# Causal attention with row maxima of two heads at a time from four product terms, unmasked scores, and a triangle zeroed on GpSimd

### What is the reference?

```python
# product keys: tokens 2 x 2048, 8 heads, 32 x 32 sub-keys, best 4 of each half
s0 = jnp.einsum('bshq,kq->bshk', l2norm(q[..., :32]), l2norm(sub_key0))
s1 = jnp.einsum('bshq,kq->bshk', l2norm(q[..., 32:]), l2norm(sub_key1))
ts0, ti0 = jax.lax.top_k(s0, 4)
ts1, ti1 = jax.lax.top_k(s1, 4)
w = jax.nn.softmax(top_k(ts0[..., :, None] + ts1[..., None, :], 16))
eh = jax.nn.gelu(jnp.einsum('bshkd,bsd->bshk', expert_down[idx], x), approximate=False)
out = jnp.einsum('bshko,bshk->bso', expert_up[idx], eh * w)
...
# attention: batch 2, 2048 positions, 16 heads of 16
Q, K = _rope_pair(x @ Wq + bq, x @ Wk + bk)
scores = jnp.einsum('bhqd,bhkd->bhqk', Q, K)
scores = jnp.where(causal, -jnp.inf, scores)
attn = jax.nn.softmax(scores / jnp.sqrt(jnp.float32(HEAD_DIM)), axis=-1)
ctx = jnp.einsum('bhqk,bhkd->bhqd', attn, V)
return ctx.reshape(b, n, d) @ Wo + bo
```

### What does the change do?

Product keys: ACT copies the raw scores out of PSUM, POOL scales them, and DVE's scaling goes; POOL adds heads 4 to 7 onto heads 0 to 3 before PE sums, which now takes 4 matmuls instead of 8.

```diff
+HPAIRS = HPG // 2
+MTERMS = 4
+MHALF = MTERMS * HD
+TERM_AT = ([n * HD for n in range(TERMS)],
+           [MHALF + n * HD for n in range(MTERMS)] + [32 + n * HD for n in range(TERMS - MTERMS)])
+SHIFT_AT = (TERMS * HD, 0)
+ROWS_OF = (TERMS * HD + 1, P)
...
-                            for x in range(PK_HEADS):
+                            for x in range(PK_HEADS // 2):
                                 last = nc.tensor.matmul(turned[:, e, t * P:(t + 1) * P], prod[:, t, x, e * P:(e + 1) * P], ident[:],
-                                                        start=x == 0, stop=x == PK_HEADS - 1)
+                                                        start=x == 0, stop=x == PK_HEADS // 2 - 1)
...
+                def raw(k, slot):
+                    act.wait_ge(sc_ok, k + 1)
+                    if not isinstance(k, int) or k > 1:
+                        act.wait_ge(search, (k - 2) * PER_K + 3)
+                        act.wait_ge(scaled, k - 1)
+                    nc.scalar.activation(s_[:, slot], pS[:], ACT.Copy).then_inc(s_ok, 1)
                 def exps(k, slot):
-                    act.wait_ge(s_ok, k + 2)
-                    if not isinstance(k, int) or k > 1:
-                        act.wait_ge(prod_ok, k * 2 - 2)
-                    nc.scalar.activation(ex[:, slot], s_[:, slot], ACT.Exp).then_inc(ex_ok, 1)
+                    act.wait_ge(scaled, k + 1)
+                    nc.scalar.activation(ex[:, slot], ex[:, slot], ACT.Exp).then_inc(ex_ok, 1)
...
                 def step(n, b, i, final):
+                    if not (final and i == 3):
+                        exps(n + 1, (i + 1) % 2)
+                    if not (final and i >= 2):
+                        raw(n + 2, i % 2)
                     if i % 2 == 0 and not final:
                         queries(b + 2 + i // 2, i // 2)
...
+                def scale(k, b, h, slot):
+                    pool.wait_ge(s_ok, k + 2)
+                    pool.wait_ge(inv_ok, b * 2 + 3)
+                    if not isinstance(k, int) or k > 1:
+                        pool.wait_ge(prod_ok, k * 2 - 2)
+                    nc.gpsimd.tensor_tensor(ex[:, slot].rearrange("p t (a k) -> p (t a) k", k=NKEY),
+                                            s_[:, slot].rearrange("p t (a k) -> p (t a) k", k=NKEY),
+                                            inv[:, h, slot * 2 * SETS:(slot + 1) * 2 * SETS].unsqueeze(2).broadcast_to((P, 2 * SETS, NKEY)),
+                                            ALU.mult).then_inc(scaled, 1)
...
+                        if not (final and i == 3):
+                            scale(k + 1, b + (i + 1) // 2, (i + 1) // 2 % 2, (i + 1) % 2)
...
+                            nc.gpsimd.tensor_tensor(prod[:, t, 0:PK_HEADS // 2], prod[:, t, 0:PK_HEADS // 2],
+                                                    prod[:, t, PK_HEADS // 2:], ALU.add).then_inc(multiplied, 1)
+                            pool.wait_ge(multiplied, (k * 2 + t) * 2 + 2)
                             clipped = prod[:, t, 0, PK_EXP - 1:]
                             nc.gpsimd.tensor_tensor(clipped, clipped, last_w[:, slot, t], ALU.add).then_inc(prod_ok, 1)
+                scale(0, 0, 0, 0)
...
-                def scale(k, b, h, slot):
-                    dve.wait_ge(sc_ok, k + 1)
-                    dve.wait_ge(inv_ok, b * 2 + 3)
-                    if not isinstance(k, int) or k > 1:
-                        dve.wait_ge(ex_ok, k - 1)
-                    nc.vector.tensor_tensor(s_[:, slot].rearrange("p t (a k) -> p (t a) k", k=NKEY),
-                                            pS[:].rearrange("p t (a k) -> p (t a) k", k=NKEY),
-                                            inv[:, h, slot * 2 * SETS:(slot + 1) * 2 * SETS].unsqueeze(2).broadcast_to((P, 2 * SETS, NKEY)),
-                                            ALU.mult).then_inc(s_ok, 1)
```

```diff
         self.rowsT, self.v_pad = rowsT, v_pad
-        self.q = sb("q", [P, 2, HPG, SEQ], BF16)
-        self.k = sb("k", [P, 2, HPG, SEQ], BF16)
+        self.q = sb("q", [P, 2, 2, HPAIRS, SEQ], BF16)
...
+    def load_constants(self, sp, inp, wo):
+        for t, src in ((self.masks, inp["c_masks"]), (wo, inp["Wo"]), (self.bo, inp["bo"].broadcast_to((P, D)))):
+            sp.dma_start(t[:], src).then_inc(self.w_ok, 16)
+    def moves(self, g, s):
+        out = []
+        for n in range(TERMS):
+            for t, parts, dst in ((0, PARTS_Q, self.q), (1, PARTS_K, self.k)):
+                src = self.rowsT[t, parts[n], bass.ds(g * HPG * HD, HPG * HD), :].rearrange("(r a d) s -> a d r s", a=2, d=HD)
+                for odd in range(2):
+                    at = TERM_AT[odd][n]
+                    out.append((dst[at:at + HD, s, odd], src[odd]))
+        out.append((self.v[:, s], self.v_pad[bass.ds(g, 1), :, :, :].rearrange("a p t c -> p (a t) c")))
+        return out
     def load(self, sp, g, s):
-        for t, parts, dst in ((0, PARTS_Q, self.q), (1, PARTS_K, self.k)):
-            for n, part in enumerate(parts):
-                src = self.rowsT[t, part, bass.ds(g * HPG * HD, HPG * HD), :].rearrange("(h d) s -> d h s", d=HD)
-                sp.dma_start(dst[n * HD:(n + 1) * HD, s], src).then_inc(self.g_in[s], 16)
-        sp.dma_start(self.v[:, s], self.v_pad[bass.ds(g, 1), :, :, :].rearrange("a p t c -> p (a t) c")).then_inc(self.g_in[s], 16)
...
 def attention_units(qt):
...
     for qs in range(SUB):
         for ch in range(qt + 1):
             width = min(BLK, P * (4 * qt + qs + 1) - BLK * ch)
-            n = 1 << (BLK // width).bit_length() - 1
-            units += [(qs, ch, width, range(h, h + n)) for h in range(0, HPG, n)]
+            units += [(qs, ch, width, (0, 1))] if 2 * width <= BLK else [(qs, ch, width, (r,)) for r in range(HPAIRS)]
     return units
...
+    def arrange(self):
...
+            options = []
+            for j, at in list(negated.items())[:1]:
+                options.append((max(pe, at, bank_at[banks(1)[0]]), 0, "R", j))
+            for j, at in list(copied.items())[:1]:
+                options.append((max(pe, at, bank_at[banks(1)[0]]), 1, "T", j))
+            if u_next < len(self.units) and len(negated) < 2:
+                options.append((max([pe] + [bank_at[b] for b in banks(2)]), 2, "U", u_next))
+            if s_next < 2 * n_steps:
+                n, pair = s_next // 2, s_next % 2
+                j = self.item_of[n]
+                if j in row_at and n < v_next + 4 and not (n >= 4 and n - 4 not in valued):
+                    options.append((max(pe, scored_at[pair], row_at[j]), 3, "S", (n, pair)))
+            if v_next < n_steps and 2 * v_next + 1 < s_next:
+                at = made[v_next]
+                if self.steps[v_next][2] == 0:
+                    at = max(at, sum_at)
+                options.append((max(pe, at), 4, "V", v_next))
+            at, _, kind, what = min(options)
+            if kind == "R":
...
+            elif kind == "U":
+                j, u = self.units[u_next]
+                _, ch, w, pairs = self.unit(j, u)
+                two = banks(2)
+                events.append(("U", j, u, [(b, bank_by[b]) for b in two]))
+                diag = ch == self.place(j)[1]
+                pe = at + len(pairs) * (0.03 + 0.00042 * w + (0.14 if diag else 0.0))
+                for side, b in enumerate(two):
...
+            elif kind == "S":
+                n, pair = what
+                events.append(("S", n, pair))
+                pe = at + 0.03 + 0.00086 * width(n) + (0.12 if width(n) < BLK or self.steps[n][2] == 4 * self.steps[n][1] else 0.0)
+                act = max(act, pe + 0.1) + 0.19 + 0.00167 * width(n)
+                scored_at[pair] = act
```

```diff
+                def place(rnd, b, j):
+                    sp.wait_ge(row_ok, rnd * ITEMS + j + 1)
+                    sp.nop().then_inc(relay, 1)
+                    s, qt = b.place(j)
+                    for h in range(HPG):
+                        at = SHIFT_AT[h % 2]
+                        sp.dma_start(q[at:at + 1, s, h % 2, h // 2, qt * BLK:(qt + 1) * BLK],
+                                     mrow[32 * h:32 * h + 1, j % 2, :]).then_inc(row_in[j % 2], 16)
+                def one_round(rnd, b):
+                    for e in b.events:
+                        if e[0] == "R":
+                            place(rnd, b, e[1])
+                        elif e[0] == "V" and not (b.final and e[1] >= PER):
+                            s, n = e[1] // PER, e[1] % PER
+                            moves = operands.moves(rnd * 2 + s + 1, 1 - s)[2 * n:2 * n + 2]
+                            if moves:
+                                sp.wait_ge(pv, rnd * STEPS + e[1] + 1 + RING)
+                                for dst, src in moves:
+                                    sp.dma_start(dst, src).then_inc(g_in[1 - s], 16)
...
+                    for e in b.events:
+                        if e[0] == "S" and e[2] == 1:
+                            _, qt, kt = b.steps[e[1]]
+                            r = kt - 4 * qt
```

(134 more changed lines are left out.)

416 lines of the change are left out of this document (209 added, 207 removed).

### Where does the old version spend its time?

The page is one execution under the profiler, slowest core; times in us unless marked ns, Lnnn a source line. Parts: engine busy times, 40 slices in busy tenths (PEclk is TensorE's granted clock), DMA queues, the critical chain, the costliest instruction groups (busy, mean ns, idle before and its releaser), DMA issues. The chain is left out here.

```text
span 2246.3 us, 34134 instructions
## 1 busy us (share of the span) xinstructions
PE 1986.5 (88%) x10814; PEld 1055.6 (47%) x10814; DVE 1438.7 (64%) x4001; ACT 925.6 (41%) x1172; POOL 429.7 (19%) x404
## 2 busy tenths in 40 slices
PE   4989997999976753899997999799999999899997
PEld 3445554677764431233332333233333334677776
DVE  7467884788885964778775777578777870211111
ACT  3013432433312340166664656456666666212221
POOL 4000000344443556000000101000000005222221
PEclk8899999999988985599998999799999999999999
DMA  4200000000003459001304050401304002523220
GB/s 141 95 0 0 0 0 0 1 1 1 1 1 133 128 151 204 1 1 20 49 8 61 1 67 2 68 1 19 50 8 60 1 1 101 182 87 114 105 87 14
DMA packets 65506, 110.44 MB, mean 49 GB/s; under 512 B 13848, under 2 KB 48926, under 8 KB 62544
## 3 DMA queue, kind: packets, MB, share of 16 engines
q1 hardware_dynamic: 55888, 97.20, 18.1%
q0 software_dynamic: 9472, 11.41, 1.9%
HBM read 71.71 MB, written 40.18 MB: 50 GB/s over the span
## 5 line engine op out<-in xcount | busy, mean ns | idle before, releaser
L1761 DVE TENSOR_REDUCE at_peak<-at_pM 128x1 f32<-128x512 f32 (+3 forms) x1120 | 712.2, 673 | 247.8 <-PE at_pM L1608 138.4
L1711 ACT ACTIVATE at_prob<-at_pS 128x1024 f32<-128x1024 f32 (+3 forms) x640 | 550.2, 897 | 347.6 <-PE at_pS L1634 188.9
L1608 PE MATMUL at_pM<-op_k,op_q 96*128 96x512 bf16 (+3 forms) x1280 | 433.1, 369 | 65.6 <-ACT at_masksb L1700 35.5
L1634 PE MATMUL at_pS<-op_q,op_k 97*128 97x512 bf16 (+3 forms) x1280 | 360.8, 352 | 19.4 <-issue 17.7
L1608 PEld LDWEIGHTS at_pM<-op_k,op_q 96*128 96x128 bf16 x1280 | 118.5, 99 | 452.3 <-DVE at_peak L1761 370.5
L1648 PE MATMUL at_pO<-at_prob,op_v 128*17 128x512 f32 (+3 forms) x2560 | 303.7, 541 | 4.6 <-issue 4.6
L1573 POOL DMA_DIRECT2D op_q<-at_mrow x128 | 61.3, 485 | 900.0 <-ACT at_mrow L1719 894.3
L884 POOL TENSOR_TENSOR pk_prod<-pk_a,pk_ex 128x2048 f32<-128x2048 f32 x32 | 116.3, 3635 | 491.5 <-DVE pk_a L979 463.5
L1634 PEld LDWEIGHTS at_pS<-op_q,op_k 97*128 97x128 bf16 x1280 | 116.3, 99 | 123.5 <-ACT at_prob L1711 37.4
L1977 PE MATMUL me_pH<-me_xT,ex_w 128*128 128x320 f32 x512 | 141.3, 437 | 0.6 <-DVE me_xT L2026 0.6
L1987 PE MATMUL me_pO<-ex_w,me_h 128*128 128x256 f32 x640 | 139.6, 379 | 0.6 <-ACT me_h L2008 0.6
(11 more groups left out here) (233 smaller groups left out, 2466.6 us busy)
## 6 DMA issues: line engine op xcount, KB each, us to landing
ex_w<-in_w SPq DMA_DIRECT2D x16, 1024.0 KB, 8.4
split_rows<-pj_parts SPq DMA_DIRECT2D x32, 384.0 KB, 3.3
op_q<-split_rows SPq DMA_DIRECT2D x48, 256.0 KB, 9.3
op_k<-split_rows SPq DMA_DIRECT2D x48, 256.0 KB, 18.9
moe_in<-ss_empty SPq DMA_DIRECT2D x20, 258.0 KB, 3.8
ex_xe<-moe_in SPq DMA_DIRECT2D x8, 645.0 KB, 4.4
v_padded<-pj_vp SPq DMA_DIRECT2D x32, 136.0 KB, 3.0
op_v<-v_padded SPq DMA_DIRECT2D x8, 544.0 KB, 23.7
```

The source lines that it names most:

```text
L1608: last = nc.tensor.matmul(bank, q[0:MROW, s, h, i * P:(i + 1) * P], k[0:MROW, s, h, ch * BLK:ch * BLK + width], start=True, stop=ch < qt)
L1634: last = nc.tensor.matmul(pS[:, pair, x, r * P:], k[0:ROWS, s, h, kt * P:(kt + 1) * P], q[0:ROWS, s, h, qt * BLK + r * P:(qt + 1) * BLK], ...
L1711: nc.scalar.activation(prob[:, step % RING, pair * 2:pair * 2 + 2, r * P:], pS[:, pair, :, r * P:], ACT.Exp, scale=HD ** -0.5).then_inc(p_ ...
L1761: nc.vector.tensor_reduce(peak[:, heads[0]:heads[0] + n, qs, ch], pM[:, bank_of(it, u), 0:n * width].rearrange("p (h k) -> p h k", h=n), A ...
```

### How fast was the old version?

| What | Value |
|---|---|
| profiled execution, its time / its span | 2248.1 us / 2246.3 us |
| busy share of PE, DVE, ACT, POOL | 88%, 64%, 41%, 19% |
| attention, first maxima matmul to last reduction | 875.4 to about 1849 us |
| attention, DVE reductions L1761 (x1120) | 712.2 us, 673 ns each |
| attention, ACT exponentials L1711 (x640) | 550.2 us, 897 ns each |
| attention, PE maxima L1608 (x1280) | 433.1 us, 369 ns each |
| attention, PE scores L1634 (x1280) | 360.8 us, 352 ns each |
| attention, PE values L1648 (x2560) | 303.7 us |
| PE weight load of the maxima L1608 waiting for the DVE reduction L1761 | 370.5 us, 653 times |
| product keys, first product to last | 401.4 to about 677 us |
| slice 505 to 561 (product keys) | PE 54.2, DVE 46.7, ACT 20.2, POOL 22.8 us of 56 |
| slice 1291 to 1347 (attention) | PE 54.5, DVE 43.9, ACT 33.5, POOL 1.9 us of 56 |
| slice 1403 to 1460 (attention) | PE 43.0, DVE 29.5, ACT 23.6 us of 57, granted clock 0.80 |

### What was predicted before the run?

PE was taken to bound the attention, with DVE next after the change. From 2242 us, 115 for attention steps, 30 for loads and 30 for product keys came off, 20 for POOL waits went on: about 2085 us, range 2010 to 2160.

### Faster or slower?

New time over old: 0.9496, so faster.

The changed kernel took 2130.22 us (median of 4 runs, 2128.73 to 2132.2) beside 2243.99 us for the kernel before: a ratio of 0.9496, 95% interval 0.9475 to 0.9516. It is 5.0% or 114 us faster; 2085 us had been forecast, with 2010 to 2160 us as the range.

| Stretch | before, us | after, us | difference |
|---|---|---|---|
| start to the first maxima reduction | 876.4 | 856.4 | -20.0 |
| first reduction to first values pass | 66.3 | 34.7 | -31.6 |
| first to last values pass | 948.1 | 882.1 | -66.0 |
| ... the 192 whole steps | 591.5 (median 3.13) | 498.7 (median 2.61) | -92.8 |
| ... the other 128 steps | 356.5 | 383.2 | +26.7 |

What follows compares the result with a forecast made beforehand.

Steps and rivals of the forecast that it cites:

- DVE becomes the bound: Attention's whole step: PE falls to 2.35 us, DVE needs 2.52 us and so becomes the bound; step taken as 2.75 us.
- 0.38 us over about 300 steps' worth gives 115 us: Attention steps shorten from 3.13 to 2.75 us by running two heads' maxima at once, dropped masks partly included.
- the dropped masks of the scores: Attention: removing 512 score masks, about 0.055 us each in the queue, saves 28 us, partly counted in the 115 us.
- Loads spread and constants early, 30 us: Spread loads and early constants give back some 30 us of idle PE at the start and where groups change.
- Values wait for GpSimd, 20 us charged: Attention: values of 128 diagonal steps now wait for POOL (GpSimd), charged as a loss of 20 us.
- Product keys, 30 us: Product keys' step falls from about 16.5 to 14.5 us, POOL's own step growing to about 13; 30 us less over 16 steps.
- The sum: Whole kernel: 2242 - 115 - 30 + 20 - 30, about 2085 us.
- The other side: Attention: array halves don't overlap and diagonal steps each stall PE about 1.2 us, ending near 2300 us; chance of slower 0.05.

### Why was the prediction right or wrong?

The direction and the cause were right, and 2130 us lies in the forecast range of 2010 to 2160 us, 45 us above the likeliest time of 2085 us.

**Main cause.** The kernel is 114 us faster because the maxima matmuls of two heads run at the same time on the two row halves of the array. With both in the same half and all else as changed, the kernel took 2269.5 us beside 2247.5 us before the change, so this overlap is worth 137 us. All the rest of the change together costs 22 us; with the maxima on full rows, without overlap and without the changes of tiling between maxima and scores, it took 2235.1 us, so the rest would be worth 11 us if it weren't for those changes. In the profile of the kernel with both in the same half, the start of the attention is 21 us earlier and the stretch from there to the first values 28 us shorter than before the change, but the steps at the diagonal blocks take 432 us instead of 357 us.

**"DVE becomes the bound".** Wrong. A whole step is one block of 128 keys below the diagonal against 512 queries of four heads. The forecast counted 2.35 us of PE and 2.52 us of DVE for a step. Measured, the step went from 3.13 to 2.60 us, and PE fills it: values 0.98, maxima 0.33, scores 0.97, maxima 0.32 us. With DVE reading only half of each bank the step stayed at 2.60 us. The term that was missing is the change of tiling: matmuls on half rows between matmuls on full rows cost 0.10 us at each of the step's two changes between maxima and scores. With the maxima on full rows the step of the kernel without overlap fell from 3.03 to 2.83 us.

**"0.38 us over about 300 steps' worth gives 115 us".** The total came out near by luck, from errors that cancel. The 192 whole steps gained 93 us, 0.48 us each on average and not 0.38 us, the stretch before the first values 32 us, and the 128 steps at the diagonal lost 27 us: 98 us in all, and some 121 us if the 23 us of GpSimd's zeroing, below, are not counted against it. By the timeline the diagonal steps lost because the row of maxima that a block of 512 queries needs before its scores was no longer ready in time: 13 distances of over 5 us between values passes (159 us) replaced 4 (42 us); no run got these rows ready earlier, so this cause is not shown. There DVE did matter: with each reduction reading half its columns these steps fell by 26 us and the kernel by 30 us. What the dropped masks of the scores gave, which the forecast put at 28 us and partly into the 115 us, no run took apart. They stood in the diagonal steps alone, so they are no part of what a whole step gained.

**Loads spread and constants early, 30 us.** The size was about 10 us too large. The first reduction starts 20.0 us earlier, and with the old product keys in the changed kernel it still starts 20.5 us earlier, so this doesn't come from the product keys. Which of the two changes to the loads gave it wasn't tried apart; PE's wait at that place was 36 us for a constant and is 23 us for the first values of V. Where groups change it gave little: from one values pass to the next it was 14.4 and 14.5 us there in the two longest cases before, and 10.4, 14.4 and 10.5 us at the changes of loop round after.

**Values wait for GpSimd, 20 us charged.** The size was right by luck: with GpSimd's zeroing of the exponentials above the diagonal left out, the kernel was 23 us faster. The place was wrong. It isn't spread over 128 diagonal steps: 14.1 us of it is one wait, in which the first triangle stands behind 32 scatter DMAs on GpSimd.

**Product keys, 30 us.** This is the step that failed with the largest error. With the old product keys in the changed kernel the time was 2130.2 us, the same as with the new ones. The forecast held GpSimd's step to be about 13 us; between successive pairs of tiles it is 16.8 us, beside 17.4 us before, which the forecast had put at 16.5 us. An addition of 1024 columns with two full operands takes 2.49 us on average, where the sum of 13 us leaves about 1.8 us, half of a product of 3.64 us, and DVE's masking and the additions wait for each other. With the addition left out the step was 15.0 us and the kernel 28 us faster. What PE saved went into waits for GpSimd. For the addition the Trainium skill, GPSIMD Engine Reference, section 3.1 Elementwise, gives 4497 ns for 2048 columns of f32; half of that, 2.25 us, is an estimate by that page, and the trace is near it: 2.35 us at the median, 2.49 us on average.

**The sum.** In place of 115 + 30 - 20 + 30 = 155 us stand about 121 + 20 - 23 + 0 = 118 us in the profiled spans, which differ by 117 us.

**The other side.** The rival was that the halves don't overlap, ending near 2300 us. They overlap, but its price was nearly right: without the overlap the kernel took 2269 us and was slower than before.

### What carries over to other kernels?

Two half-array matmuls at the cost of one are worth much where PE is full, but count the changes of tiling around them: 0.1 us each is half of a 512-column bf16 matmul, so put matmuls of one tiling side by side. Where two engines look equally full, halve the work of one of them before believing which is the bound. Work moved to a third engine has to be priced in that engine's own rows for the same kind of operands, with what it makes other engines wait for, and in its queue: a 0.6 us triangle cost 14 us because it stood behind scatter DMAs.

### What did the runs show of the hardware?

- A change between matmuls on 64 rows and on 97 or 128 rows cost 0.10 us at full clock; two 64-row matmuls of 512 columns on different halves took 0.39 us together, on the same half 0.60 us.
- DVE instructions with two operands in SBUF and GpSimd's two-operand instructions took turns here: the one that started later lasted longer by about what was left of the other. DVE's masking of the product keys' exponentials, 128x1024, 1.22 us alone, lasted until 1.08 us after GpSimd's instruction had ended: 3.24 us with 2.15 us left of an addition, 1.45 us with 0.36 us left of a product, 1.80 us with 0.71 us left of a scaling. An instruction of 128x128, 0.28 us alone, took 1.93 and 1.88 us beside two scalings. GpSimd's addition took 2.34 to 2.37 us, and 3.14 to 3.38 us in the five places where a masking ran at its start. DVE's reduction with one operand kept its 1.22 us. In the kernel before, GpSimd's products and the maskings never ran at the same time, and the masking took 1.23 us. The Trainium skill, GPSIMD Engine Reference, section 1. Specifications, says that the SBUF interfaces are shared with VectorE, with contention for instructions with two SBUF inputs, and the trace agrees.
- Zeroing the triangles of four heads, 128x512 f32, took GpSimd 0.64 us.
